# A decoder layer on eight cores: the opening's order of rotary tables, context norm and value-output product

## The diff under test

On ScalarE's transfer queue the rotary tables go ahead of the context. On VectorE and GpSimd the rotation of head 0 goes ahead of the context's statistics, root and shift. On TensorE the value-output product of the first four heads and the projections of head 2 move: the projections behind the scores of head 0, the product behind these and ahead of the context's transposes (it was behind the scores of head 1). The idle matmuls go from 16, 2 and 2 to 9 at the start, 5 between the projections of heads 0 and 1, 4 after those of head 1, and 4 after those of head 2.

```diff
-    IDLE_START, IDLE_ROPE, IDLE_LN2, IDLE_T, IDLE_S, IDLE_LN3 = 16, 2, 10, 3, 6, 8
+    IDLE_START, IDLE_ROWS, IDLE_ROPE, IDLE_LN2, IDLE_T, IDLE_S, IDLE_LN3 = 9, 5, 4, 10, 3, 6, 8
...
             head_rows(0)
+            keep_clock(pe, IDLE_ROWS, bank(CB))
             head_rows(1)
-            keep_clock(pe, IDLE_ROPE, bank(CB))
-            head_rows(2)
             keep_clock(pe, IDLE_ROPE, bank(CB))
             for k in range(1, AH + 4):
                 if k == 1:
                     head_scores(0)
+                    head_rows(2)
+                    keep_clock(pe, IDLE_ROPE, bank(CB))
+                    value_output_weights(0)
                     pe.wait_ge(ln_c.out, CT)
                     for t in range(CT):
                         last = pe.transpose(PS[:, CB, t * P:(t + 1) * P], ctx_tok[:, t, :], ident)
...
                 if k == 2:
-                    value_output_weights(0)
                     head_rows(4)
...
-            act.dma_start(ctx_tok[:].rearrange("p t d -> p (t d)"), packed(a, "ctx_tok")).then_inc(in_ctx, 16)
             act.dma_start(a_rope[:, 0, :], packed(a, "a_rope", 0, S)).then_inc(in_cos, 16)
             act.dma_start(a_rope[:, 1, :], packed(a, "a_rope", S, 2 * S)).then_inc(in_sin, 16)
+            act.dma_start(ctx_tok[:].rearrange("p t d -> p (t d)"), packed(a, "ctx_tok")).then_inc(in_ctx, 16)
...
-            dve.wait_ge(in_ctx, 16)
-            ln_stats(dve, ln_c, ctx_tok)
-            dve.tensor_scalar(c_mean[:], ln_c.mv[:, :, 0], -1.0, None, ALU.mult).then_inc(c_neg, 1)
             for k in range(AH + 3):
...
                     last.then_inc(a_rot, 1)
+                if k == 0:
+                    dve.wait_ge(in_ctx, 16)
+                    ln_stats(dve, ln_c, ctx_tok)
+                    dve.tensor_scalar(c_mean[:], ln_c.mv[:, :, 0], -1.0, None, ALU.mult).then_inc(c_neg, 1)
...
-            pool.wait_ge(p_half, 1)
-            ln_rstd(pool, ln_c)
-            pool.wait_ge(ln_c.rstd, 1)
-            pool.wait_ge(c_neg, 1)
-            pool.tensor_tensor(c_shift[:], c_mean[:], ln_c.r[:], ALU.mult).then_inc(c_off, 1)
...
                     pool.tensor_tensor(rot[:, k % 2, 0, :], rot[:, k % 2, 0, :], rot[:, k % 2, 1, :], ALU.add)\
                         .then_inc(a_sum, 1)
+                if k == 0:
+                    pool.wait_ge(p_half, 1)
+                    ln_rstd(pool, ln_c)
+                    pool.wait_ge(ln_c.rstd, 1)
+                    pool.wait_ge(c_neg, 1)
+                    pool.tensor_tensor(c_shift[:], c_mean[:], ln_c.r[:], ALU.mult).then_inc(c_off, 1)
```

## The computation

```python
q = jnp.einsum('bim,mhd->bhid', x, wq)
k = jnp.einsum('bim,mhd->bhid', x, wk)
v = jnp.einsum('bim,mhd->bhid', x, wv)
q = rope(q)
k = rope(k)
s = jnp.einsum('bhid,bhjd->bhij', q, k) / jnp.asarray(D_HEAD, q.dtype)
...
p = jax.nn.softmax(s, axis=-1)
o = jnp.einsum('bhij,bhjd->bhid', p, v)
return jnp.einsum('bhid,hdm->bim', o, wo)
...
ctx = layer_norm(context, ln_ctx_g, ln_ctx_b)
kv = ctx @ Wkv
```

## The kernel as it stood

| what | before |
|---|---|
| time, median of 3 runs | 139.09 us (138.88 to 139.17) |
| the profiled execution: its time, and its span on the slowest core | 138.95 us, 137.1 us |
| busy share of the span: PE, DVE, ACT, POOL | 92%, 63%, 52%, 55% |
| PE busy from 7.70 to 9.20 us, 9.20 to 12.00 us, 14.80 to 17.20 us | 1.50, 2.20 and 2.11 us |
| PE busy from 17.20 to 30.00 us, and from 30.00 to 44.00 us | 12.71 of 12.80 us, 14.00 of 14.00 us |
| the first two weight transfers of 128 KB, issued from 1.17 us on: median from issue to landing | 5.2 us |
| the two rotary tables of 128 KB, issued at 1.18 and 1.66 us: median from issue to landing | 5.3 us |
| the context, 256 KB, issued at 0.74 us: from issue to landing | 3.3 us |

### One profiled run, no edit

How to read it: one execution, slowest core, us unless ns; L and a number is a source line. 1 busy time by engine, 2 the same in 40 slices (tenths; PEclk the granted TensorE clock), 3 DMA queues, 4 the chain that set the end, 5 groups by cost and what they waited for, 6 DMA issues and landing times.

```text
span 137.1 us, 3065 instructions; the slowest of 8 cores (136.2 to 137.1 us)
## 1 busy us (share of the span) xinstructions
PE 126.7 (92%) x1164; PEld 90.8 (66%) x1164; DVE 86.3 (63%) x204; ACT 70.9 (52%) x177; POOL 75.5 (55%) x73
## 2 busy tenths in 40 slices
PE   6998999999999999999999999978989999999970
PEld 2366668987788577566667666654746574899970
DVE  0449899989697736436967967476299663243132
ACT  3042868665863527554354352300698874565640
POOL 2306765999999898899699599834100001110001
PEclk9999999999999999999999999999999999999999
DMA  4899999400000899940000000000000000000000
GB/s 119 179 274 269 311 321 318 134 2 0 0 0 5 175 303 280 301 173 6 0 7 0 0 5 0 0 5 0 0 2 0 5 2 0 0 5 0 0 0 19
DMA packets 5214, 11.04 MB, mean 81 GB/s; under 512 B 840, under 2 KB 2256, under 8 KB 5200
## 3 DMA queue, kind: packets, MB, share of 16 engines
q1 hardware_dynamic: 4768, 10.33, 25.5%
q10 hardware_dynamic: 432, 0.52, 1.5%
HBM read 10.79 MB, written 0.07 MB: 79 GB/s over the span
## 4 chain that ended last, share of the span: by engine, by line
PE 56%; issue 14%; DVE 13%; POOL 9%; ACT 6%; POOLq 0%; DVEq 0%; ACTq 0%
PE PS L572 7%; PE PS L615 7%; PE PS L116 6%; PE PS L512 4%; DVE xrd L1043 4%; PE PS L628 3%; POOL kT L1200 3%; POOL kT L1202 3%; PE PS L480 3%; PE PS L469 3%; PE PS L460 2%; PE PS L502 2%; ACT f_hi L907 2%; ACT arena_x L916 2%; DVE arena_x L1039 2%
## 5 line engine op out<-in xcount | busy, mean ns | idle before, releaser
L886 ACT ACTIVATE arena_x<-PS 128x1024 f32<-128x1024 f32 x16 | 15.5, 1022 | 16.7 <-PE PS L572 16.7
L1039 DVE TENSOR_SCALAR arena_x<-arena_x 128x1024 f32<-128x1024 f32 x16 | 15.4, 981 | 10.5 <-ACT arena_x L886 10.5
L572 PE MATMUL PS<-qS,kT 32*128 32x256 f32 x256 | 16.1, 387 | 0.7 <-POOL kT L1202 0.3
L615 PE MATMUL PS<-arena_x,xv 128*32 128x256 f32 x256 | 15.4, 381 | 0.4 <-DVE arena_x L1039 0.4
L572 PEld LDWEIGHTS PS<-qS,kT 32*128 32x128 f32 x256 | 12.6, 184 | 4.2 <-issue 3.8
L116 PE MATMUL PS<-idle 128*128 128x512 bf16 x44 | 13.4, 455 | 1.3 <-POOL idle L1205 1.3
L1219 POOL TENSOR_TENSOR arena_a<-arena_a 128x512 f32<-128x512 f32 x8 | 10.2, 1277 | 5.9 <-DVE arena_a L1002 5.9
L615 PEld LDWEIGHTS PS<-arena_x,xv 128*32 128x32 f32 x256 | 8.0, 110 | 6.6 <-DVE arena_x L1039 1.2
L1252 POOL TENSOR_TENSOR xs<-arena_x 128x512 f32<-128x512 f32 x8 | 11.3, 1435 | 0.6 <-DVE arena_x L1039 0.6
L954 ACT ACTIVATE k_t<-PS,arena_a 128x128 f32<-128x128 f32 x32 | 9.1, 365 | 5.0 <-PE PS L754 5.0
L1252 POOL TENSOR_TENSOR xs_b<-arena_x 128x512 f32<-128x512 f32 x6 | 9.7, 1628 | 3.4 <-DVE arena_x L1039 3.4
(11 more groups left out here) (175 smaller groups left out, 286.8 us busy)
## 6 DMA issues: line engine op xcount, KB each, us to landing
arena_a<-in_experts SPq DMA_DIRECT2D x8, 514.0 KB, 9.1
arena_a<-in_pack SPq DMA_DIRECT2D x2, 512.0 KB, 9.0
arena_x<-in_pack SPq DMA_DIRECT2D x4, 256.0 KB, 10.0
arena_a<-in_pack SPq DMA_DIRECT2D x3, 256.0 KB, 9.2
xwq<-in_pack SPq DMA_DIRECT2D x1, 512.0 KB
x_wo<-in_pack SPq DMA_DIRECT2D x1, 512.0 KB
f_wqk<-in_pack SPq DMA_DIRECT2D x1, 512.0 KB
ctx_tok<-in_pack ACTq DMA_DIRECT2D x1, 256.0 KB, 3.3
```

What stands on the lines that cost most here:

```text
L572: last = pe.matmul(PS[:, SB + i, c * S:(c + 1) * S], kT[r, n, part, ks], qS[r, n % 2, part * S:(part + 1) * S], start=(part == 0), stop=(p ...
L615: last = pe.matmul(PS[32 * i:32 * i + 32, out_bank(n), part * S:(part + 1) * S], xv[:, 2 * j + c, 4 * n + i, part, :], xp[:, s % 2, i, c, ...
L886: act.activation(xp[:, s % 2, 2 * m:2 * m + 2, :, :].rearrange("p i c n -> p (i c n)"), PS[:, SB + 2 * m:SB + 2 * m + 2, :].rearrange("p a ...
L1039: dve.tensor_scalar(p, p, CLIP_LO, CLIP_HI, ALU.max, ALU.min).then_inc(x_clip, 1)
```

## On the chip

Slower: a run takes 1.2% more time than it did.

| what | before | after |
|---|---|---|
| time, median of 6 runs each | 139.0 us (138.8 to 139.17) | 140.45 us (140.29 to 141.18) |
| ratio to before | | 1.0119 (95% interval 1.0104 to 1.0135) |
| the profiled execution: span on the slowest core | 137.1 us | 138.5 us |
| scores of head 0 start on TensorE (slowest core) | 12.10 us | 10.87 us |
| context's transposes start on TensorE (slowest core) | 12.86 us | 14.24 us |

The change makes the kernel 1.2% slower. It does what it was built to do: head 0 reaches its scores 1.23 us earlier. But the context's transposes come 1.38 us later, and the span grows by 1.4 us. On each of the eight cores they come later, by 0.8 to 2.0 us. Executions in which the cores of one die ran over 1% longer at a lower granted clock are left out of all times of this document.

A forecast was written before the change was run, and what follows sets the result against it. The prediction took a relay ending at the first softmax as the bound: with the norm some 4.4 us behind head 0's rotation, projections ending at 6.9 to 7.6 us come 0.5 to 1.2 us too late; expected 139.7 us, range 138.7 to 140.4.

The forecast's parts named there:

- TensorE is full behind the first softmax: TensorE, 17.2 us to 44 us: claimed full, with what the change frees on it before that absorbed in a wait.
- the opening is worth what it moves that: Opening, up to the first softmax: claimed worth exactly what it moves the first exponential.
- the norm, once behind the rotation, would hold the transposes: VectorE and the context's transposes: the limit passes from head 0's rotation to the norm, some 4.4 us behind it.
- rotated 2.2 us earlier to break even: Head 0's rotation on VectorE: its projections must end at 6.4 us instead of 8.58 us just to break even.
- head 0's projections would end at 6.9 to 7.6 us: TensorE's opening: shorter warming probably leaves these projections at half speed, ending 0.5 to 1.2 us too late.
- the product's old place gives nothing back: TensorE's later queue: taking the value-output product off it gains nothing, as TensorE waits there anyway.
- the limit passes to the norm alone: Before the context's transposes: the limit passes from head 0's rotation to the context's norm, some 4.4 us after it.
- 4.4 us for the norm: Norm after head 0's rotation: 1.50 us statistics to root, 1.02 us root, about 0.2 us shift, 1.64 us scaling.
- the worked-out delay: End of head 0's projections on TensorE: 0.5 to 1.2 us later than the 6.4 us needed to break even.
- the 1.76 us assumed at half speed: Head 0's projections on TensorE: probably left at half speed by shorter warming, 1.76 us, not 0.88 us.
- the sixteen idle matmuls of the kernel before as running at half speed to their end: TensorE's start: idle matmuls read as at half of full speed for their 6.39 us; nine at 0.43 us end near 5.2 us.
- TensorE waits there anyway: TensorE's later queue: the reason given why moving the value-output product off it gives nothing back.

## Review

### Why the direction was right and the size wrong

**The main cause.** The kernel became slower because the context's transposes, and behind them the first softmax, start 1.38 us later; from their start to the end of the span a core needs 124.2 to 124.4 us in either kernel. Two moves hold them, almost equally long. The context's norm, put behind the rotation of head 0, makes its result at 14.01 us. The projections of head 2, four idle matmuls and the value-output product, put ahead of the transposes on TensorE, occupy it until 14.24 us. Each costs time by itself: the norm's move alone, added to the kernel before, gave 141.39 and 141.74 us, the product's move alone 139.98 us, against 139.0 us. In the changed kernel each hides the other: with the product put back and the idle matmuls left out the time fell only from 140.45 to 140.1 us, and with the norm put back (and the context's transfer with it) the distance from head 0's scores to the transposes was 3.38 us, against 3.37 us; with both put back it was 1.52 us. What was left of it were the projections of head 2: moved behind the transposes as well, they brought the time from 139.98 to 139.27 us. The gain of the change, scores of head 0 at 10.87 us instead of 12.10 us, is smaller than what was put between the scores and the transposes (3.37 us instead of 0.76 us): 2.61 - 1.23 = 1.38 us.

**What held.** The prediction said that TensorE is full behind the first softmax and that the opening is worth what it moves that; the nearly constant 124.3 us from the transposes to the end bears this out, but for single cores of other runs whose granted clock fell later in the span (125.3 to 125.7 us). It said that the norm, once behind the rotation, would hold the transposes and that head 0 would have to be rotated 2.2 us earlier to break even. It said that head 0's projections would end at 6.9 to 7.6 us; in the trace they ended at about 7.36 us, and head 0 was rotated 1.22 us earlier. It said that the product's old place gives nothing back; with the product alone moved, the whole 0.89 us stayed in the time.

**What failed.** The size, and with it one step of the mechanism. The forecast was 139.7 us, range 138.7 to 140.4 us; the time was 140.45 us, 1.45 us over the kernel before instead of some 0.6 us. The mis-sized term is how much later the transposes come: 1.38 us, where the prediction had worked out 0.5 to 1.2 us.

The step that was wrong is that the limit passes to the norm alone. TensorE's own list ahead of the transposes was put at nothing without a reason: the prediction asked only what the product's old place gives back, not what its new place holds up. On the slowest core that list, 0.86 + 0.86 + 0.89 us behind head 0's scores, ended last. From the end of the rotation (9.48 us) to the transposes (14.24 us) it took 4.76 us, where the prediction put 4.4 us for the norm. The norm was also a little longer than that: 4.6 us with the product put back and the idle matmuls left out, and 4.6 us with the norm's move alone. With 4.76 us the sum comes out: 4.76 us, less the 2.16 us of the kernel before, less the 1.22 us by which the rotation came earlier, is 1.38 us. That the list was only 0.2 us longer than the norm is luck; the prediction had no term that would have caught a longer one.

The rest is the choice within the worked-out delay. The forecast stands near its low end, while the late projections alone gave 0.96 us (an end at 7.36 us, not at the 6.4 us of breaking even). On the slowest core they took 2.02 us, more than the 1.76 us assumed at half speed. The prediction also read the sixteen idle matmuls of the kernel before as running at half speed to their end; at 0.43 us each they would need 6.8 us, not 6.39 us, so the last of them already ran at the full level.

**Half speed was a part of it, not the cause.** Idle matmuls of 512 columns start 0.43 us apart in the opening (512 columns in 0.43 us, the 1.2 GHz level) and take 0.86 us for four after head 0's scores (the 2.4 GHz level). The Trainium skill, "TensorE: Matmul & The Clock Gate", section "Wait — 56ns, not 53.3ns?", states 426.7 ns and 215.7 ns for these two; the trace agrees (0.86 us / 4 = 215 ns). In the changed kernel, core 4 and core 7 made head 0's projections wholly or nearly at the lower level (2.04 and 1.91 us); cores 1 and 6 made them in 1.10 us, and their transposes came at 13.83 and 14.10 us nevertheless, since they began later (5.82 and 6.09 us, against 5.30 us on core 4). So with full speed on core 4, core 6 would have set the span of this execution, at 138.4 us instead of 138.5 us; a changed kernel with all cores at full speed was not run. Half speed did cost the gain where nothing else held the transposes: with norm, context's transfer, product and the projections of head 2 all taken from ahead of them, and 9, 5 and 4 idle matmuls, the kernel took 139.27 us, with three cores at half speed in the opening and five that started the transposes 1.2 to 1.5 us before the slowest core of the kernel before.

### What to carry to other kernels

When work is moved off a wait, follow what stood on the other side of it: the norm was free while VectorE waited for the first head, and its move alone cost at least 2.4 us once it stood behind that head. A step with two releasers of nearly the same time must have both counted, and an experiment that takes one away shows next to nothing; take away both, and add each to the old kernel by itself. "TensorE waits there anyway" holds only for work placed behind the instruction that ends the wait, not ahead of it.

### What the runs showed of the hardware that was not expected

With another order of the transfers on ScalarE's queue, a transfer on another queue landed at another time. With the context ahead of the rotary tables and nine idle matmuls, the first weights, on the sync engine's queue, landed at 6.39 us in one run and at 6.65 us in another (issued from 1.17 us on); with the tables ahead, the projections that need them began at 5.30 us on the changed kernel's slowest core, directly behind the idle matmuls, and on its core 1 the weights landed at 5.68 us. The cores differ: with the tables ahead they began at 4.55 to 6.09 us in the changed kernel, with the context ahead at 5.02 to 6.79 us in the three runs that took the order back, on most cores after 6.1 us. The Trainium skill, "DMA: Bandwidth & Descriptors", section "Issuing engines are not separate DMA queues", states that transfers of different issuing engines run on the same 16 engines and interleave; these landings agree. The chains of those three runs begin with this landing, which, with the half speed on some of their cores, is the likely reason why they came out slower than expected; the order by itself was not run, so its share is not shown.

The speed of the first matmuls after a short pause differed from core to core in one and the same execution. In the run with the norm, the context's transfer and the product put back, TensorE paused for the weights after nine idle matmuls; core 0 then made head 0's projections in 1.10 us, core 1 in 2.04 us and its next five idle matmuls in 2.10 us. The pause was 0.9 us on core 0 and 1.45 us on core 1, but its length does not tell them apart: core 7 paused 1.19 us and took 1.10 us, core 2 paused 1.14 us and took 2.05 us. The clock column read 1.00 in these stretches on all four, so the level is to be read from the durations there. With the projections of head 2 moved behind the transposes as well, the column read 1.00 on core 5 and 0.50 on core 7 from 8.0 to 10.4 us, while the five idle matmuls took 2.28 and 2.34 us. Since the slowest of eight cores is timed, one core at the lower level is enough to set the time.
